# Query and key norm on a ScalarE square and an in-place PSUM product, with the first layer's stream on GpSimd and two weight peaks moved

**Profile.** The page is one execution under the profiler, slowest core; times in us unless marked ns, Lnnn a source line. Parts: engine busy times, 40 slices in busy tenths (PEclk is TensorE's granted clock), DMA queues, the critical chain, the costliest instruction groups (busy, mean ns, idle before and its releaser), DMA issues.

```text
span 401.7 us, 8817 instructions
## 1 busy us (share of the span) xinstructions
PE 365.4 (91%) x3407; PEld 305.2 (76%) x3407; DVE 247.7 (62%) x516; ACT 176.4 (44%) x361; POOL 132.2 (33%) x144
## 2 busy tenths in 40 slices
PE   8999597998779988999999999999999998999684
PEld 6754366755558787999999999999998665777342
DVE  0267996479875874555555555555554536854676
ACT  0155732246442623444444444444443647534171
POOL 0025300155033023666666654444330023510012
PEclk9999988998989999999999999999999999999699
DMA  8940000300054004444444434444400000000001
GB/s 298 338 197 2 3 3 2 104 0 2 3 196 121 2 8 151 140 139 142 139 139 139 139 139 140 142 140 147 146 8 0 2 0 3 2 4 0 0 2 60
DMA packets 14861, 33.58 MB, mean 84 GB/s; under 512 B 2480, under 2 KB 4464, under 8 KB 14320
## 3 DMA queue, kind: packets, MB, share of 16 engines
q1 hardware_dynamic: 12592, 31.23, 23.7%
q10 hardware_dynamic: 2240, 1.95, 1.4%
HBM read 32.49 MB, written 0.69 MB: 83 GB/s over the span
## 4 chain that ended last, share of the span: by engine, by line
PE 70%; DVE 20%; issue 5%; ACT 3%; DMA 1%; DVEq 0%; ACTq 0%
PE psum L1112 70%; DVE rc L873 3%; DVE rn L852 2%; DVE xn L800 1%; DVE rn L851 1%; DVE nt L794 1%; DVE ra L842 1%; DVE region L874 1%; ACT region L751 1%; DVE nt L796 1%; DVE nt L797 1%; DMA wb<-weights 1%; DVE km L1094 1%; PE psum L1277 1%; ACT ars L563 1%
## 5 line engine op out<-in xcount | busy, mean ns | idle before, releaser
L1112 PE MATMUL psum<-xh,split_all 128*128 128x296 f32 x544 | 122.6, 300 | 1.8 <-DVE rt L1008 1.8
L1112 PEld LDWEIGHTS psum<-xh,split_all 128*128 128x128 f32 x544 | 91.7, 188 | 2.2 <-DVE rt L1008 2.0
L454 POOL TENSOR_TENSOR split_all<-km,split_all 128x768 fp32r<-128x768 f32 x34 | 62.6, 1844 | 85.6 <-ACT split_all L673 85.6
L1112 PE MATMUL psum<-xl,split_all 128*128 128x296 f32 (+1 forms) x288 | 85.1, 300 | 0.2 <-ACT e L640 0.2
L693 ACT ACTIVATE ah<-rt 128x296 fp32r<-128x296 f32 x68 | 30.7, 452 | 78.3 <-DVE rt L1008 71.8
L1112 PEld LDWEIGHTS psum<-xl,split_all 128*128 128x128 f32 (+1 forms) x288 | 53.2, 187 | 1.8 <-issue 1.1
L1010 DVE TENSOR_TENSOR al<-rt,ah 128x296 fp32r<-128x296 f32 x64 | 30.3, 473 | 33.1 <-ACT ah L693 33.1
L1112 PE MATMUL psum<-ah,split_all 128*128 128x296 f32 x272 | 48.4, 300 | 1.4 <-ACT ah L693 1.4
L1005 DVE TENSOR_TENSOR rb<-psum,wb 128x296 f32<-128x296 f32 x64 | 29.8, 466 | 31.5 <-ACT psum L691 27.8
L1112 PEld LDWEIGHTS psum<-ah,split_all 128*128 128x128 f32 x272 | 40.7, 189 | 1.8 <-ACT ah L693 1.8
L1008 DVE TENSOR_TENSOR rt<-rb,psum 128x296 f32<-128x296 f32 x64 | 29.7, 463 | 5.2
(11 more groups left out here) (173 smaller groups left out, 535.1 us busy)
## 6 DMA issues: line engine op xcount, KB each, us to landing
km<-in_experts SPq DMA_DIRECT2D x34, 384.0 KB, 3.9
wb<-weights SPq DMA_DIRECT2D x32, 296.0 KB, 3.7
w_sb<-in_w SPq DMA_DIRECT2D x2, 1024.0 KB, 11.9
region<-in_x SPq DMA_DIRECT2D x6, 296.0 KB, 5.6
region<-in_g_wo SPq DMA_DIRECT2D x1, 1024.0 KB, 5.0
region<-in_l_wo SPq DMA_DIRECT2D x1, 1024.0 KB, 4.7
region<-in_w_lin ACTq DMA_DIRECT2D x6, 128.0 KB, 6.6
qkv_sb<-in_qkv_w SPq DMA_DIRECT2D x1, 768.0 KB, 6.1
```

Of the source, the lines that this page charges most:

```text
L454: nc.gpsimd.tensor_tensor(wl[i], ring[i], wh[i].bitcast(f32), ALU.subtract)\
L1112: return nc.tensor.matmul(out_, lhsT, rhs, start=start, stop=stop, skip_group_check=True)
```

**Starting point.**

| what | value |
|---|---|
| profiled execution | 403.54 us, span 401.7 us |
| mean granted TensorE clock | 0.975 |
| busy PE / DVE / ACT / POOL | 365.4 / 247.7 / 176.4 / 132.2 us |
| 30 to 130 us of the span, chain of waits | two attention layers, VectorE and TensorE in turn |
| 40 to 50 us: busy DVE / PE / ACT / POOL | 9.27 / 5.50 / 7.15 / 4.12 us |
| 90 to 100 us: busy DVE / PE / ACT / POOL | 9.79 / 8.23 / 6.15 / 5.27 us |
| granted clock, 50 to 70 us and 90 to 100 us | 0.83 |
| mask matmuls of one pair to those of the next, 52.10 to 54.59 us | 2.49 us |

**Computes.**

```python
def qk_norm(x):
    return x * lax.rsqrt(mean(x * x, axis=-1, keepdims=True) + 1e-6)

x = layernorm(h)                                              # the stream of the two layers
x = x + global_latent_attn(rmsnorm(x, norm1_w), ...)          # layer 0: q, k = qk_norm(rope(q)), qk_norm(rope(k))
x = x + local_gqa_attn(rmsnorm(x, norm2_w), ...)              # layer 1: the same norm
h = h + x
...
# FFN: per-tensor scales need max|w1| and max|w2|
scale = max(max(abs(w)), 1e-6) / 127
```

**Modification.** Three things are changed together. The Newton step of the query and key norm loses one VectorE instruction: ScalarE squares the table's root, VectorE writes mean square times that square back into its PSUM bank, and the last product reads it from there (its factor of -2 in both queries and keys is taken out in the exponential's scale). The layer norm of the stream goes from VectorE to GpSimd, between the units of layer 0 and the norm of layer 1. The reductions of the FFN weights go from layer 1's pairs to the end of layer 0, before and behind the addition to the stream. TensorE gets 12 filling matmuls in layer 0, ahead of its first wait for values.

```diff
+ATTENTION_BUSY = 12
 # GpSimd
+            def layer_norm_stream(hf):
+                pool.wait_ge(s_ars, 2 + hf + 1)
+                y, v, t = ars0[:, half(hf)], var[:, half(hf)], nt[:, half(hf)]
+                link(nc.gpsimd.tensor_tensor(t, v, y, ALU.mult))
+                link(nc.gpsimd.tensor_tensor(t, t, y, ALU.mult))
+                link(nc.gpsimd.tensor_scalar(t, t, -0.5, 1.5, ALU.mult, ALU.add))
+                link(nc.gpsimd.tensor_tensor(t, t, y, ALU.mult))
+                nc.gpsimd.tensor_tensor(x0[:, :, half(hf)], xc[:, :, half(hf)],
+                                        t.unsqueeze(1).broadcast_to([P, C, HALF]), ALU.mult).then_inc(s_x0s, 1)
             rope_sums(0)
+            for hf in range(2):
+                layer_norm_stream(hf)
             norm_weighted(1, vector("norm2"))
 # ScalarE, qk_units
                         nc.scalar.activation(rs[:, (u - 1) % 2, :], ps[(u - 1) % 2][:, 0:HALF],
                                              ACT.Abs_reciprocal_sqrt, bias=eps[:, 2:3]).then_inc(s_qars, 1)
+                        act_e.wait_ge(s_qars, m + 1)
+                        nc.scalar.activation(rs2[:, (u - 1) % 2, :], rs[:, (u - 1) % 2, :], ACT.Square)\
+                            .then_inc(s_qars2, 1)
 # ScalarE, attention
-                                             scale=HD ** -0.5).then_inc(s_e, 1)
+                                             scale=HD ** -0.5 * (0.25 if a < 2 else 1.0)).then_inc(s_e, 1)
 # VectorE, qk_units
-                        dve.wait_ge(s_qars, n)
-                        y, t = rs[:, k, :], rn[:]
-                        if n >= 2:
-                            dve.wait_ge(s_qk, n - 1)
-                        link(nc.vector.scalar_tensor_tensor(t, ps[k][:, 0:HALF], eps[:, 2:3], y, ALU.add, ALU.mult))
-                        link(nc.vector.scalar_tensor_tensor(t, t, -0.5, y, ALU.mult, ALU.mult))
+                        dve.wait_ge(s_qars2, n)
+                        t = ps[k][:, 0:HALF]
+                        link(nc.vector.scalar_tensor_tensor(t, t, eps[:, 2:3], rs2[:, k, :], ALU.add, ALU.mult))
                         dve.wait_ge(s_rscaled, n)
-                        ins = nc.vector.scalar_tensor_tensor(dst, t, 1.5, rt[:, k, :], ALU.add, ALU.mult)
+                        ins = nc.vector.scalar_tensor_tensor(dst, t, -3.0, rt[:, k, :], ALU.add, ALU.mult)
 # VectorE, the two layers
                 for p in range(PAIRS):
                     normalise_grouped(a, p)
-                    if a == 0 and p in (1, 3):
-                        layer_norm_stream(p // 2)
-                    if a == 1 and p == 1:
-                        dve.wait_ge(s_ffw, 32)
-                    if a == 1 and p in (1, 4):
-                        nc.vector.tensor_reduce(pk[:, p // 4:p // 4 + 1], (w1_sb, w2_sb)[p // 4][:], AX.X, ALU.max,
-                                                apply_absolute_value=True).then_inc(s_pk, 1)
+                if a == 0:
+                    dve.wait_ge(s_ffw, 32)
+                    weight_peak(0, w1_sb)
                 for hf in range(2):
                     dve.wait_ge(s_wo, 2 * a + hf + 1)
+                    if a == 0:
+                        dve.wait_ge(s_x0s, hf + 1)
 ...
+                if a == 0:
+                    weight_peak(1, w2_sb)
 # TensorE, attention
                         if a < 2 and p == 1:
+                            if a == 0:
+                                keep_busy(3, ATTENTION_BUSY)
                             pe.wait_ge(s_v, a + 1)
                             pe.wait_ge(s_qk, NPROJ * (a + 1))
```

More of the change, by code:

```diff
@@ L146, in program @@
         rs = sb("rs", [P, 2, HALF])
-        rn = sb("rn", [P, HALF])
+        rs2 = sb("rs2", [P, 2, HALF])
         e = sb("e", [P, 2, EC + EP - S])
@@ L243, in program @@
         s_xn = sem("normalised_ready")
+        s_x0s = sem("attention_stream_normalised")
         s_x0 = sem("attention_stream_ready")
@@ L255, in program @@
         s_qars = sem("qk_table_rsqrt_ready")
+        s_qars2 = sem("qk_table_rsqrt_squared")
         s_qk = sem("qk_ready")
@@ L422, in norm_weighted @@
                     if n == 1:
-                        pool.wait_ge(s_x0, 2 + hf + 1)
+                        pool.wait_ge(s_x0, hf + 1)
                     else:
@@ L443, in rope_sums, with link @@
                         .then_inc(s_rscaled, 1)
+            own = [0]
+            def link(ins):
+                own[0] += 1
+                ins.then_inc(s_pool_own, 1)
+                pool.wait_ge(s_pool_own, own[0])
+            def layer_norm_stream(hf):
[7 more added lines that the diff above has]
+                                        t.unsqueeze(1).broadcast_to([P, C, HALF]), ALU.mult).then_inc(s_x0s, 1)
             pool.wait_ge(s_tok, 2)
@@ L557, in norm @@
                     else:
-                        act_e.wait_ge(s_x0, 2 + hf + 1)
+                        act_e.wait_ge(s_x0, hf + 1)
                         src = x0
@@ L567, in layer_norm_scale @@
                 act_e.wait_ge(s_xn, hf + 1)
-                nc.scalar.activation(var[:, half(hf)], ps[2 + hf][:, 0:HALF], ACT.Copy)
+                nc.scalar.activation(var[:, half(hf)], ps[2 + hf][:, 0:HALF], ACT.Identity, bias=eps[:, 0:1])
                 nc.scalar.activation(ars0[:, half(hf)], ps[2 + hf][:, 0:HALF], ACT.Abs_reciprocal_sqrt,
@@ L774, in bc @@
                 return ap.broadcast_to(dims)
[L776 to L780, removed]
             def centre(n):
@@ L801, in norm_apply, with weight_peak @@
                                             bc(t.unsqueeze(1), [P, C, HALF]), ALU.mult).then_inc(s_xn, 1)
[L803 to L810, removed]
+            def weight_peak(k, w):
+                nc.vector.tensor_reduce(pk[:, k:k + 1], w[:], AX.X, ALU.max, apply_absolute_value=True).then_inc(s_pk, 1)
             def reduce_peaks(k, n, bank, count):
```

**Estimate beforehand.** The prediction took VectorE to set the pace in both attention layers. Units 4, layer 0's stream norm 4.6 and layer 1's reductions 4.2, less 1.8, made 11 us, so 392.5 us, range 389 to 397.5 us.

**Outcome.** Run time went down by 4.1%.

The changed kernel takes 388.29 us (median of 4, 386.38 to 388.95) against 404.6 us (median of 4) for the kernel before: a ratio of 0.9587, 95% interval 0.9531 to 0.9642, so 4.1% faster, about 16.7 us. The profiled executions have spans of 401.7 and 386.7 us (the span runs from the first to the last instruction).

What follows compares the result with a forecast made beforehand.

Steps and rivals of the forecast that it cites:

- VectorE's relief: Both attention layers: VectorE sets the pace, busy 9.27 of 10 us from 40 us and 9.79 from 90 us.
- 8.8 were forecast: Pairs: 4.6 us from layer 0's stream norm and about 4.2 us from layer 1's two reductions leave them.
- 4 us forecast: Query and key units: about 1 us of VectorE each, partly usable before TensorE limits; 2 us a layer, 4 in all.
- VectorE's last product would no longer be stretched beside GpSimd: Units' norm: the product, 0.78 us in the mean against 0.47 undisturbed, no longer reads two SBUF operands.
- a lower TensorE clock: Both layers' pairs: 16 pairs about 1 us longer at low clock, about 408 us; slower by over 1% given 0.04.
- The deduction of 1.8 us: Taken off the gain for the second reduction, which may delay layer 1's norm, and for the 12 filling matmuls.

**Why the prediction was right in its direction and too small in size.**

**The main cause is VectorE's relief, as forecast.** In both attention layers VectorE set the pace. The stretch from a layer's first pair to its last pair's values fell by 4.17 us in layer 0 (14.59 to 10.42), where the layer norm of the stream left VectorE, and by 3.99 us in layer 1 (13.24 to 9.25), where the weight reductions left: 8.2 us where 8.8 were forecast. The query and key units brought 2.62 and 2.93 us. Together these are 13.7 of the profile's 15.0 us.

**The first step that failed: the units were sized too small, 4 us forecast and 5.6 measured.** The forecast took TensorE's own work as 2.6 us a unit and let that cap the gain at 2 us a layer. In the changed kernel a unit of layer 1 takes 2.27 us on the chain, all TensorE, and the trace of the kernel before already had one unit's eight matmuls at 2.26 us. That VectorE's last product would no longer be stretched beside GpSimd was right: 782 ns before, 466 after, with the product now read from PSUM. A part of the gain in layer 1's units could also have been TensorE's clock, which was low there before; with that stretch at full clock and no work moved, the first values came only about 0.3 us sooner.

**The second step that failed: the clock stood only among the risks.** The forecast named a lower TensorE clock as the way to lose, and its sum put at nothing the low clock that the kernel before already showed. But before, TensorE waited for VectorE ahead of the last pairs (2.17 and 0.82 us idle in layer 0, 2.82 us in layer 1) and ran at half clock for about 3 us around the start of both output projections (mean granted clock 0.84 and 0.85). With VectorE relieved it is 1.00 there, and the way from the last pair's values to the last addition is 1.47 and 1.61 us shorter: 3.1 us, none of it in the sum. Filling matmuls in those waits of the kernel before, with no work moved, brought both projections from 9.92 and 9.45 to 8.32 us; the time fell by a ratio of 0.9955 (0.9915 to 0.9994). So the clock's part is shown in the projections, and in the kernel's time it is small, 0.2 to 3.4 us. The 3.1 us also belong to one execution: of the kernel before, two executions at a mean granted clock of 0.983 took 399.78 and 399.94 us, and four at 0.956 to 0.958 took 404.71 to 405.30. Units (+1.6) and clock (+3.1), less the pairs (-0.6), are the difference between the 11.0 us forecast and the profile's 15.0.

**The deduction of 1.8 us came out by luck.** It was meant for the second reduction and the 12 filling matmuls. The second reduction ahead of layer 1's norm cost 0.76 us. Without the fillers the kernel took 389.05 us against 388.29, a difference within the noise, and its attention layers were as long (63.35 us against 63.50 from the first values to the last addition). The other 1.03 us went behind the attention layers, with the expert stretch 1.4 us longer in this profile at a granted clock of 0.84 from 139 to 150 us. Without the fillers the same stretch ran at 1.00; what lowers it stays open.

**Tried alone, the parts gave less than the sum, which added them up as if each stood by itself.** The new query and key norm alone gave 4.6 us (ratio 0.9887). The stream's norm on GpSimd and the moved reductions, with the old norm kept, gave 5.4 us (0.9866). Both together gave 16.7 us. With the old norm, GpSimd's stream work ran beside VectorE's last norm instructions and stretched them from 0.47 to 1.10 and 1.58 us, so that the first pair came 3.07 us late and at the low clock. With GpSimd's stream work put off until the first pair was divided, the moves without the new norm took 394.7 us (ratio 0.9781, about 8.9 us). The new norm, whose products take one operand from PSUM, is what lets GpSimd work there at once: beside the same stream work its products took 0.52 and 0.47 us. The other way round, the new norm alone brought the first values 2.95 us forward and lost more than half of that in layer 0, where the first pairs and the projection (10.44 us) ran partly at low clock. How the remaining interaction divides was not taken further.

**What to carry to other kernels.**

When a vector engine is relieved, price the matrix engine's wait too: look up the granted clock in the stretch behind the wait, and count what the same matmuls take at full clock. Where an engine is to become the next limit, take its price from a stretch of the trace in which it already is the limit. Before work goes to GpSimd, see which VectorE instructions will run beside it and whether they read two SBUF operands; feeding one operand from PSUM took the conflict away here. Test the parts of a joint change one by one, since here each alone was worth a third of the whole or less.

**What the runs showed of the hardware.**

GpSimd beside VectorE: products of two SBUF operands went from 0.47 to as much as 1.58 us, two masks of an SBUF tile from 0.64 to 1.80 together; products with one operand in PSUM stayed at 0.51 and 0.47, and the reciprocals from PSUM at 1.08. The masks have one SBUF input; why they were stretched too, no run here shows. The Trainium skill, SBUF — State Buffer, "Who interferes with whom", says that a VectorE instruction with two SBUF inputs contends with a GpSimd instruction that reads SBUF, and one with at most one SBUF input outside the two-port modes does not; the trace agrees for the products (1.58 us against 0.47, and 0.51 with one operand in PSUM).

A wait's length alone did not decide the clock. TensorE was idle 2.67 us ahead of layer 0's first values both with the new norm alone and in the changed kernel without fillers, and in both these first values took 0.46 us. With the new norm alone the clock then fell (granted 0.53 from 47 to 48 us), and the second pair's values took 0.72 us; in the other run it stayed at 1.00 and they took 0.46. What makes the difference stays open.
